# Non-local attention behind a local one: weighted sums in steps of two, and the last two denominators on VectorE and TensorE

**Trace summary.** The page is one execution under the profiler, slowest core; times in us unless marked ns, Lnnn a source line. Parts: engine busy times, 40 slices in busy tenths (PEclk is TensorE's granted clock), DMA queues, the critical chain, the costliest instruction groups (busy, mean ns, idle before and its releaser), DMA issues.

```text
span 642.0 us, 10365 instructions; the slowest of 8 cores (628.9 to 642.0 us)
## 1 busy us (share of the span) xinstructions
PE 613.8 (96%) x4012; PEld 349.4 (54%) x4012; DVE 485.0 (76%) x752; ACT 328.0 (51%) x616; POOL 426.5 (66%) x243
## 2 busy tenths in 40 slices
PE   9989999798999999999999999999999999999893
PEld 3345455466766555555655556555555565555442
DVE  2487786998798878778777787778778787788395
ACT  2140312313115777566765676657666575666750
POOL 3026686889522468697777867787778776877750
PEclk9998888887876999999999999999999999999996
DMA  8520000002455697697876979769697696977901
GB/s 184 113 64 15 1 2 2 2 2 58 103 120 115 138 186 160 140 188 148 173 160 127 194 142 189 148 130 199 137 192 146 134 196 132 189 148 149 188 17 26
DMA packets 15441, 77.94 MB, mean 121 GB/s; under 512 B 2528, under 2 KB 2528, under 8 KB 7520
## 3 DMA queue, kind: packets, MB, share of 16 engines
q0 software_dynamic: 8640, 62.92, 48.8%
q1 hardware_dynamic: 6464, 14.08, 10.0%
q10 hardware_dynamic: 288, 0.27, 0.2%
HBM read 5.96 MB, written 2.10 MB: 13 GB/s over the span
## 4 chain that ended last, share of the span: by engine, by line
PE 71%; DVE 20%; ACT 4%; issue 3%; POOL 2%; DVEq 0%; POOLq 0%
PE ps L1009 17%; PE ps L1076 15%; PE ps L985 12%; DVE tmax L1142 11%; PE ps L597 6%; DVE quads_late L1162 4%; PE ps L614 3%; PE ps L645 3%; PE ps L1022 2%; PE ps L1023 2%; PE ps L646 2%; DVE av L408 2%; ACT prob L1129 2%; PE ps L676 2%; PE ps L1031 1%
## 5 line engine op out<-in xcount | busy, mean ns | idle before, releaser
L1142 DVE TENSOR_REDUCE tmax<-ps 128x1 f32<-128x512 f32 x512 | 312.6, 682 | 87.7 <-PE ps L985 87.6
L1129 ACT ACTIVATE prob<-ps 128x512 f32<-128x512 f32 x512 | 263.8, 630 | 151.3 <-PE ps L1076 150.7
L1076 PE MATMUL ps<-th,ph 100*128 100x512 f32 x512 | 218.1, 430 | 4.6 <-ACT prob L1129 1.4
L985 PE MATMUL ps<-ph,th 96*128 96x512 f32 x512 | 214.2, 421 | 0.2
L1076 PEld LDWEIGHTS ps<-th,ph 100*128 100x128 f32 x512 | 97.0, 190 | 101.4 <-ACT prob L1129 39.5
L901 POOL TENSOR_TENSOR quads_late<-prob 128x2048 f32<-128x2048 f32 x22 | 100.5, 4570 | 39.8 <-ACT prob L1129 39.8
L1009 PE MATMUL ps<-prob,gt 128*32 128x512 f32 x1024 | 120.0, 597 | 0.0
L985 PEld LDWEIGHTS ps<-ph,th 96*128 96x128 f32 x512 | 99.7, 195 | 23.0 <-DVE tmax L1142 9.0
L549 POOL TENSOR_TENSOR acc<-acc,av 128x512 f32<-128x512 f32 x49 | 63.3, 1292 | 22.5 <-DVE av L408 18.4
L408 DVE TENSOR_TENSOR av<-ps,vp 128x512 f32<-128x512 f32 x72 | 47.7, 685 | 20.4 <-PE ps L646 20.4
L918 POOL TENSOR_TENSOR quads_late<-quads_late 128x1024 f32<-128x1024 f32 x22 | 59.3, 2698 | 3.7 <-DMA quads_late<-prob 3.7
(11 more groups left out here) (92 smaller groups left out, 549.2 us busy)
## 6 DMA issues: line engine op xcount, KB each, us to landing
quads_late<-prob POOLq DMA_DIRECT2D x44, 1024.0 KB, 7.5
quads_early<-prob POOLq DMA_DIRECT2D x16, 1024.0 KB, 8.3
xw<-in_x SPq DMA_DIRECT2D x16, 297.0 KB, 6.1
out_dram<-osb SPq DMA_DIRECT2D x16, 128.0 KB, 2.3
th<-kp SPq DMA_DIRECT2D x16, 64.0 KB, 2.0
ph<-kp SPq DMA_DIRECT2D x16, 64.0 KB, 2.0
th<-kp SPq DMA_DIRECT2D x2, 512.0 KB, 8.5
ph<-kp SPq DMA_DIRECT2D x2, 512.0 KB, 9.3
```

The source lines that it names most:

```text
L985: nc.tensor.matmul(ps[:, ring_bank("slot", n), :], th[j][0:KR, q0:q0 + P], ph[j][0:KR, (k // 4) * CH:(k // 4 + 1) * CH], start=True, stop= ...
L1076: nc.tensor.matmul(ps[:, n % SCORE_BANKS, :], ph[j][0:KR + ROWS, t * P:(t + 1) * P], th[j][0:KR + ROWS, cols], start=True, stop=True).then ...
L1129: nc.scalar.activation(prob[:, prob_slot(g, t), :], ps[:, (MT * g + t) % SCORE_BANKS, :], ACT.Exp).then_inc(exp_done, 1)
L1142: nc.vector.tensor_reduce(tmax[:, m % 2, k % 4, k // 4:k // 4 + 1], ps[:, ring_bank("slot", n), :], AX_X, ALU.max).then_inc(max_free, 1)
```

**Old kernel.**

- time before, median of 3: 643.08 us
- profiled execution: 643.83 us
- its span (slowest core, core 5): 642.0 us
- spans of the 8 cores: 628.9 to 642.0 us
- TensorE matmuls busy: 613.8 us (96%)
- VectorE, GpSimd, ScalarE busy: 485.0, 426.5, 328.0 us
- chain that ended last: PE 71%, DVE 20%, ACT 4%, issue 3%, POOL 2%
- exp of a tile, mean of 10 back to back from 577.34 us: 0.51 us
- maximum of a slot, mean of 11 back to back from 576.62 us: 0.61 us
- granted TensorE clock, 215 to 625 us (the stretches looked at): 1.00
- granted TensorE clock, 625 to 642 us: 0.71

**Task.**

```python
g_x     = proj(x, Wg, bg).transpose(0, 2, 1)      # n = 4096 positions, 32 channels
theta_x = proj(x, Wt, bt).transpose(0, 2, 1)
phi_x   = proj(x, Wp, bp)
f = jnp.einsum('bnd,bdm->bnm', theta_x, phi_x)    # 4096 x 4096 per image
y = jnp.einsum('bnm,bmd->bnd', jax.nn.softmax(f, axis=-1), g_x)
out = jnp.einsum('od,bdhw->bohw', Ww, y) + bw + x
```

**Change tried.** The weighted sums come two steps at a time, after tiles 18, 24, 31 and tile 5 of the next block, and not three, three and two after 13, 24 and tile 2 of the next. The copy of the sums moves from tile 3 to 8, the projection from 13 to 11, the row's transposes from 28 to 31; the transposes back stay at 24. The slots run ten ahead and not eight. In the block before the last, VectorE adds the last two quads and joins the sums, which GpSimd did. In the last block VectorE adds quads 0 to 4, and TensorE sums that total and quads 5 to 7 over partitions in 16 matmuls against a tile whose first column is one (`last_denominator`); VectorE copies the result from PSUM. The output of blocks 13 and 14 is placed at tiles 11 to 28 of the last block. Semaphore counts for the added memsets are left out of the diff below, as is the declaration of the two new semaphores.

```diff
@@ -140,6 +140,7 @@
 
         self.th = [sb("th0", [P, HW], F32R)]
         self.ph = [sb("ph0", [P, HW], F32R)]
+        self.ones = sb("ones", [P, CI])
         self.gt = sb("gt", [P, MT, 2 * CI])
         self.tmax = sb("tmax", [P, 2, 4, CHUNKS])
         self.yn = sb("yn", [P, 4, P])
@@ -168,10 +169,14 @@
 
     @block.gpsimd
     def _(pool):
+        nc.gpsimd.memset(both.ones[:], 0.0).then_inc(both.consts1_set, 1)
+        pool.wait_ge(both.consts1_set, 1)
+        nc.gpsimd.memset(both.ones[:, 0:1], 1.0).then_inc(both.consts1_set, 1)
+        pool.wait_ge(both.consts1_set, 2)
         nc.gpsimd.memset(both.yn[:], 0.0).then_inc(both.consts1_set, 1)
-        pool.wait_ge(both.consts1_set, 1)
+        pool.wait_ge(both.consts1_set, 3)
         nc.gpsimd.memset(both.ph[0][KR:KR + ROWS, :].bitcast(F32), 1.0).then_inc(both.consts1_set, 1)
-        pool.wait_ge(both.consts1_set, 2)
+        pool.wait_ge(both.consts1_set, 4)
         nc.gpsimd.memset(both.nmax[:], 0.0).then_inc(both.consts1_set, 1)
 
 
@@ -746,7 +751,7 @@
             return ctx.enter_context(nc.semaphore(name))
 
         w_out, w_z, ident = both.const["w_out"], both.const["w_z"], both.const["ident"]
-        xb, yn, ps, gt = both.xb, both.yn, both.ps, both.gt
+        xb, yn, ones, ps, gt = both.xb, both.yn, both.ones, both.ps, both.gt
 
         ysb = sb("ysb", [P, 2, CH])
         osb = sb("osb", [P, CH])
@@ -804,26 +810,29 @@
 
 
         STEPS = MT // 4
-        STEPS_AFTER = {13: (0, 1, 2), 24: (3, 4, 5), MT + 2: (6, 7)}
-        AFTER_COPY = 3
-        AFTER_OUT, AFTER_BACK = 13, 24
-        LAST_OUT = 29
+        STEPS_AFTER = {18: (0, 1), 24: (2, 3), 31: (4, 5), MT + 5: (6, 7)}
+        AFTER_COPY = 8
+        AFTER_OUT, AFTER_BACK = 11, 24
+        END_OUT, END_BACK = {11: BLOCKS - 3, 20: BLOCKS - 2}, {16: BLOCKS - 3, 28: BLOCKS - 2}
+        END_ADDED = 5
         SLOTS = 4 * CHUNKS
         SCALE_AFTER_SLOT = 9
         LOW_AFTER_SLOT = (3, 15)
-        LEAD = 8
+        LEAD = 10
         FIRST_LEAD, ROW_AT = 4, 3
-        TWO_AFTER = (3, 9, 15, 21)
-        AFTER_NMAX, AFTER_ROW, AFTER_ROW_COPY = SLOTS - 1 - LEAD, 28, 29
+        TWO_AFTER = (3, 6, 9, 12, 15, 18)
+        AFTER_NMAX, AFTER_ROW, AFTER_ROW_COPY = SLOTS - 1 - LEAD, 31, 31
 
         def out_after(g, t):
 
-            if g >= 2 and t == AFTER_OUT:
-                return [g - 2]
-            return [g - 1] if g == BLOCKS - 1 and t == LAST_OUT else []
+            if g == BLOCKS - 1:
+                return [END_OUT[t]] if t in END_OUT else []
+            return [g - 2] if g >= 2 and t == AFTER_OUT else []
 
         def back_after(g, t):
 
+            if g == BLOCKS - 1:
+                return [END_BACK[t]] if t in END_BACK else []
             return [g - 2] if g >= 2 and t == AFTER_BACK else []
 
         def slots_after(g, t):
@@ -849,7 +858,7 @@
                 turns += [("slot", n) for n in slots_after(g, t)]
                 turns += [("out", f) for f in out_after(g, t)] + [("back", f) for f in back_after(g, t)]
                 turns += [("row", g + 1)] if g + 1 < BLOCKS and t == AFTER_ROW else []
-        turns += [("back", BLOCKS - 2), ("out", BLOCKS - 1), ("back", BLOCKS - 1)]
+        turns += [("z", BLOCKS - 1), ("out", BLOCKS - 1), ("back", BLOCKS - 1)]
         turn_of = {turn: i for i, turn in enumerate(turns)}
 
         def ring_bank(kind, n):
@@ -876,7 +885,9 @@
         def wait_quad_summed(engine, g, k):
 
             if g == BLOCKS - 1:
-                engine.wait_ge(pair_added, 2 * k + 1)
+                engine.wait_ge(end_step, 6)
+            elif g == BLOCKS - 2 and k >= 6:
+                engine.wait_ge(end_step, k - 5)
             elif k in quad_in:
                 engine.wait_ge(quad_in[k], 16 * (g + 1))
             else:
@@ -939,14 +950,11 @@
                     fold(g - 1, 0)
                 add_two(g, 1)
                 add_quad(g, 5)
-                add_quad(g, 6)
+                if g < BLOCKS - 2:
+                    add_quad(g, 6)
                 if g >= 1:
                     fold(g - 1, 1)
                     join(g - 1)
-            add_quad(BLOCKS - 2, 7)
-            fold(BLOCKS - 2, 0)
-            fold(BLOCKS - 2, 1)
-            join(BLOCKS - 2)
 
         @block.tensor
         def _(pe):
@@ -1010,6 +1018,16 @@
                                           gt[:, t, g // CHUNKS * CI:(g // CHUNKS + 1) * CI],
                                           prob[:, prob_slot(g, t), :], start=(s == 0), stop=(s == STEPS - 1))
                 mm.then_inc(pv_done, 1)
+
+            def last_denominator(n, total, j):
+
+                g = BLOCKS - 1
+                if n == 0:
+                    free_bank("z", g)
+                for i in range(4):
+                    mm = nc.tensor.matmul(ps[CI * i:CI * i + CI, ring_bank("z", g), :], ones[:], total[:, i, :],
+                                          start=(n == 0), stop=(n == j))
+                mm.then_inc(z_mm, 1)
 
             def project_out(f):
 
@@ -1088,11 +1106,17 @@
                             weighted_sum(g - 1, s)
                     for s in STEPS_AFTER.get(t, ()):
                         weighted_sum(g, s)
-            for t in sorted(STEPS_AFTER):
-                if t >= MT:
-                    for s in STEPS_AFTER[t]:
-                        weighted_sum(BLOCKS - 1, s)
-            transpose_back(BLOCKS - 2)
+            g = BLOCKS - 1
+            pe.wait_ge(end_step, 5 + END_ADDED - 1)
+            last_denominator(0, quad_sum(g, 0), 3)
+            last_denominator(1, quad(g, 5), 3)
+            pe.wait_ge(exp_done, MT * g + 28)
+            last_denominator(2, quad(g, 6), 3)
+            for s in STEPS_AFTER[max(STEPS_AFTER)][:-1]:
+                weighted_sum(g, s)
+            pe.wait_ge(exp_done, MT * (g + 1))
+            last_denominator(3, quad(g, 7), 3)
+            weighted_sum(g, STEPS - 1)
             project_out(BLOCKS - 1)
             transpose_back(BLOCKS - 1)
 
@@ -1148,26 +1172,54 @@
                     dve.wait_ge(row_mm, m)
                 nc.vector.tensor_reduce(nmax[:, KR:KR + 3 * (KR + ROWS + 1) + 1:KR + ROWS + 1], tmax[:, m % 2], AX_X, ALU.max, negate=True).then_inc(nmax_ready, 1)
 
-            def add_pair(k):
+            def add_late_quad(k):
+
+                g = BLOCKS - 2
+                if k == 6:
+                    dve.wait_ge(quad_in[2], 16 * (g + 1))
+                else:
+                    dve.wait_ge(end_step, 1)
+                dve.wait_ge(exp_done, MT * g + 4 * (k + 1))
+                total = quad_sum(g, 0)[:]
+                nc.vector.tensor_tensor(total, total, quad(g, k), ALU.add).then_inc(end_step, 1)
+
+            def join_late():
+
+                g = BLOCKS - 2
+                first, second = quad_sum(g, 0), quad_sum(g, 1)
+                dve.wait_ge(end_step, 2)
+                nc.vector.tensor_tensor(first[:, 0:2, :], first[:, 0:2, :], first[:, 2:4, :],
+                                        ALU.add).then_inc(end_step, 1)
+                dve.wait_ge(quad_in[5], 16 * (g + 1))
+                nc.vector.tensor_tensor(second[:, 0:2, :], second[:, 0:2, :], second[:, 2:4, :],
+                                        ALU.add).then_inc(end_step, 1)
+                dve.wait_ge(end_step, 4)
+                nc.vector.tensor_tensor(first[:, 0:2, :], first[:, 0:2, :], second[:, 0:2, :],
+                                        ALU.add).then_inc(end_step, 1)
+                dve.wait_ge(end_step, 5)
+                dve.wait_ge(z_ready, g)
+                dve.wait_ge(out_mm, g)
+                nc.vector.tensor_tensor(zsum[:], first[:, 0, :], first[:, 1, :], ALU.add).then_inc(z_ready, 1)
+
+            def add_last_quad(k):
 
                 g = BLOCKS - 1
-                total = quad_sum(g, 0)[:, 0:2, :]
                 if k == 1:
                     dve.wait_ge(z_ready, g - 1)
                 else:
-                    dve.wait_ge(pair_added, k - 1)
-                dve.wait_ge(exp_done, MT * g + 2 * k + 2)
-                pair = prob[:, prob_slot(g, 2 * k):prob_slot(g, 2 * k) + 2, :]
-                first = prob[:, prob_slot(g, 0):prob_slot(g, 0) + 2, :]
-                nc.vector.tensor_tensor(total, first if k == 1 else total, pair, ALU.add).then_inc(pair_added, 1)
-
-            def add_last():
+                    dve.wait_ge(end_step, 4 + k)
+                dve.wait_ge(exp_done, MT * g + 4 * (k + 1))
+                total = quad_sum(g, 0)[:]
+                nc.vector.tensor_tensor(total, quad(g, 0) if k == 1 else total, quad(g, k),
+                                        ALU.add).then_inc(end_step, 1)
+
+            def copy_last_denominator():
 
                 g = BLOCKS - 1
-                dve.wait_ge(pair_added, MT // 2 - 1)
+                dve.wait_ge(z_mm, 4)
                 dve.wait_ge(out_mm, g)
-                total = quad_sum(g, 0)
-                nc.vector.tensor_tensor(zsum[:], total[:, 0, :], total[:, 1, :], ALU.add).then_inc(z_ready, 1)
```

(33 more changed lines are left out.)

**Forecast.** The prediction took TensorE to set the pace over the middle of the kernel, with 1.7 us of waiting per block. It took off 21 us over 15 blocks, 4 at the end and 2 in the last block, 27 in all: 616 us, 608 to 627.

**After the run.** The edit saved 2.8% of the run time.

The changed kernel takes 625.81 us (median of 4 runs, 623.67 to 625.91), the kernel before beside it 643.2: a ratio of 0.972 (95% interval 0.969 to 0.975), 17.4 us less. The profiled execution took 623.67 us, its slowest core (core 7) 621.9.

What follows compares the result with a forecast made beforehand.

Steps and rivals of the forecast that it cites:

- the sum: Whole kernel: 21 us from the blocks, 4 from the denominator's copy and 2 from the last block, in all 27 us less.
- That mechanism: Middle blocks: waits sit where tile runs get long; five pauses six or seven tiles apart let VectorE and ScalarE catch up.
- the first wait at the eighth tile of a long run: In the run of tiles ending at 24, TensorE was said to wait from the eighth tile; no separate size.
- the blocks: Repeating block of 32 tiles: 25.7 us, 1.4 less, over 15 blocks 21 us.
- the end: Last block and ending: 4 us less by the denominator's copy, 2 more in the last block.
- the wait behind the copy of the sums at tile 3: Middle blocks, tile 3: listed among the waits that total 1.7 us per block; no separate size.
- A block was sized at 25.7 us: Middle blocks: expected at 25.7 us each against 27.10 before, 1.4 less.
- TensorE's own work stay equal: Weighted sums in each block: four pauses of 1.86 us against 7.28 us before, taken as equal.
- an earlier denominator: Ending: VectorE adds four quads, TensorE does the last three; copy some 3 us behind the last exp, 4 us less.
- a shorter last block: Last block: shorter pauses for a ScalarE that has only three score banks give 2 us more.
- The feared wait for GpSimd's sums: Blocks: GpSimd's sums come late, exp waits for slots, period near 27, time 640 us; no own chance, within 2% had 0.08.

**Why the direction was right and the sum 10 us off.**

**The main cause of the 17.4 us is the block: 27.10 us before, 25.85 after, in twelve of the sixteen blocks, 14.9 of the 20.1 us between the two traces.** Before, TensorE ran eleven pairs of score and maximum matmuls between two pauses, in which it makes the weighted sums. A pair starts every 0.47 us, but VectorE needs 0.61 us for a maximum, and the ring of four banks between the two covers the difference for some nine pairs only: the first maximum that waits for VectorE is that of the tenth. Two runs of eleven pairs took 5.70 us each where TensorE alone needs some 5.1 to 5.2 (an estimate, eleven of 0.47), and the third run waited 0.57 us for ScalarE's copy of the next block's maxima, the row. With two steps and not three in a pause the runs have six or seven pairs, VectorE catches up in each pause, the row's copy lies under two steps, and 0.21 us of waiting is left. With the steps in twos and the copy of the sums moved from tile 3 to 8, which they need, and nothing else, the block took 26.27 us and the kernel 12.6 us less; with every other change of place and the old steps the block took 27.36 us and the kernel 5.0 us more. So the steps carry two thirds of the block's gain, and the other places the rest only together with them. That mechanism was predicted, and it holds; the forecast had the first wait at the eighth tile of a long run, and the first wait of a maximum is at the tenth. The Trainium skill ("VectorE: DVE Perf Modes", "The perf-mode tier table") has a reduction of fp32 from PSUM run at one element per cycle, which at its 0.96 GHz is an estimate of 0.53 us for 512 elements; the trace has 0.61, and both are above the 0.47 of a pair.

**The measured 625.8 us lies only 1.2 us inside the forecast range of 608 to 627, nearly 10 above the forecast of 616.** Of the 27 us of the sum the traces have 20.1: the blocks came 6.1 short (21 forecast, 14.9 measured), the end 0.8 (6 and 5.2). And 2.1 us of the end came by a clock that the forecast did not reckon with; without them the time would have been some 627.9 us, an estimate, just outside the range. That the range held is in part luck.

**The first wait was read wrongly.** The prediction counted the wait behind the copy of the sums at tile 3 among those that the change removes. Moving that copy to tile 8 and nothing else left the block at 27.10 us and the time at 632.44 against 632.65 us: the run of eleven tiles ends when VectorE has given back a bank, 5.70 us either way, and a wait for ScalarE inside it is free. With short runs the same copy does cost: with the projection still at tile 13 a run of eight tiles waits 0.55 us behind it.

**A block was sized at 25.7 us and took 25.85.** The prediction had TensorE's own work stay equal. But the four pauses of two steps take 7.42 us where the old ones took 7.28, the transposes back 0.73 and not 0.59, and where a step follows a maximum directly, 0.55 us and not 0.23 lie between the two weight loads, which the old order has once per block and the new one twice. Against that stands that the first pair behind a pause takes 0.34 us and not 0.47, which the sum left out too.

**The number of blocks was wrong.** The sum took 1.4 us off fifteen blocks, 21 us. Twelve had 27.1 us to start from. Blocks 0, 1 and 14 had 26.6, 24.5 and 26.1, and while blocks 14 and 1 lost 0.8 and 0.4 us, block 0 grew by 1.2: together nothing, and not 4.2. That is the largest error in the sum. With the steps in twos and the old places block 0 took 25.9 to 26.2 us, with the old steps and the other places 27.7 to 27.8, and in the changed kernel 27.4 to 27.8, so that it is one of the other places, the longer lead of the maxima or the later row, that costs there; which one is open.

**The end was sized at 6 us; the trace has 5.2, and the slowest core can lose part of it.** The prediction gave 4 us to an earlier denominator and 2 to a shorter last block. The last block gave 2.7, to its last exp. The step that failed is that the copy of the denominator should stand some 3 us behind the last exp and so save 4: it ends 6.0 us behind it. Behind the last score TensorE still had two steps of the weighted sums, sixteen denominator matmuls in four rounds and two more steps in its queue, and the last projection starts 6.8 us behind the last exp, against 7.2 before, 0.4 us less. Leaving out two of the four rounds brought it to 5.1 us, exactly their 1.7. What the ending gains there beyond the 0.4 it gains by the clock: the projection and the transposes were granted 0.50 of the clock before, 1.2 GHz, as TensorE had waited 2.49 us for the denominator and 3.02 before that, and 1.00, 2.4 GHz, on the profiled slowest core after; from the last projection's start to the end it is 8.9 us before and 6.9 after. With the last denominators back on VectorE alone TensorE waits 5.2 us, that stretch is at 0.50 again and takes 9.0 us, and the kernel takes 628.93 us. The Trainium skill ("TensorE: Matmul & The Clock Gate", "What's actually happening") describes a clock that is low by default and that activity releases; the traces agree, with 0.50 behind the long waits and 1.00 on the core that waited only 0.75 us ahead of its last projection. It is not the same on every core: core 0 of the changed kernel had 1.00 as well up to 604 us, but 0.50 from 606, behind its last projection, and its transposes took 1.06 us.

**Part of the ending's gain is lost to the clock in the last block, which the prediction did not consider.** The last block has no maximum matmuls, and on some cores the clock falls to 1.2 GHz for some time within it (core 4 of the kernel before was granted 0.50 from 608 to 611 us). The new ending on the old order saved 5.2 us on the cores that kept their clock, but three of eight traced cores were granted 0.71 to 0.78 over its first 13 us and took 43.1 to 44.7 us from the last row's copy to the end where the others took 39, so that the time stood still, 632.04 against 632.65 us. In the changed kernel two of eight cores fell, to 0.88 over one 14 us stretch, and took 41.1 us from the last row's copy and not 39.4. With the short pauses less is lost, but the traces don't show what on TensorE decides whether a core falls. The slowest cores of three timed runs were 2 us above the traced one (624.0 against 621.9); whether that is the same 1.7 us is open, as those runs have no trace.

**The feared wait for GpSimd's sums did not come.** The strongest argument against the change was that GpSimd's sums come late at the shorter period, so that exp waits for its slots and the time stays at 640 us. Its work and the transfers fit into 25.85 us, with 21.0 us and 0.84 of the DMA time, and exp waited only for scores.

**What to carry to other kernels.**

Where one engine feeds slower consumers through a small ring and makes other work in between, count how many items the ring covers before the slower pace shows (here nine, of 0.61 against 0.47 us in four banks) and put the other work at a shorter distance; the same work in fewer and longer pauses cost 0.83 us per block of 26, and 1.25 with the places that go with it. Before crediting a wait to a change, ask what ends the run it lies in: a wait in a run that another engine bounds is free. And look at each repetition's length before multiplying: the first and the last were not like the others, and one of them grew. A gain in the ending counts only on the core that is slowest, and one that waits less on TensorE can be taken back by its clock.

**What the runs showed of the hardware that was not expected.**

- TensorE's clock in the last block differs between cores of one run with the same instructions. In the trace before, from 597.8 us, core 4 had 0.73 and 0.84 and its last exp came 33.4 us behind its last row copy; core 5 had 1.00 and 28.1 us. The old ending hid it: the cores ended 42.7 and 44.3 us behind their last row copy.
- Four of eight cores of the kernel before (0, 1, 4 and 5) were granted 0.81 from 160 to 190 us, and reached their first row copy at 193.6 to 196.0 us; the others reached it at 182.7 to 184.3. This is the 10 us between the cores' spans, and the kernel before's 632.65 us on one chip and 643.8 on another go with it, as the four kernels traced on the first reached that copy at 182.3 to 185.1 us on all cores. The window of core 5:

```profile
160.00:170.00 10.00, 9.56 (x89) 7.92 (x87) 8.38 (x15) 2.09 (x3) 9.20 (x8) 0.81 0.41 100
```

  The Trainium skill ("TensorE: Matmul & The Clock Gate", "Seeing it yourself") names a current limit that takes a whole die to 13/16 of the clock. The size agrees (0.81); the extent does not: in this run cores 0 and 1 had 0.81 while cores 2 and 3 of the same die had 1.00 between 160 and 170 us, and the measurement decides.
